# The last three states of the second scan direction taken by channel chunk, with a ring of three flow tiles and the first direction's output products in the loop

**Profiler page.** The page is one execution under the profiler, slowest core; times in us unless marked ns, Lnnn a source line. Parts: engine busy times, 40 slices in busy tenths (PEclk is TensorE's granted clock), DMA queues, the critical chain, the costliest instruction groups (busy, mean ns, idle before and its releaser), DMA issues. The chain is left out here.

```text
span 371.1 us, 6059 instructions; the slowest of 8 cores (365.7 to 371.1 us)
## 1 busy us (share of the span) xinstructions
PE 302.3 (81%) x2433; PEld 173.6 (47%) x2433; DVE 205.0 (55%) x321; ACT 119.2 (32%) x258; POOL 88.6 (24%) x71
## 2 busy tenths in 40 slices
PE   1899997956975868787789899999989849779993
PEld 1764475632432523343367444444544414747562
DVE  5999965899998879999958221112211211110113
ACT  1101153799885656775303210000010000000012
POOL 1000022016699995666602000000000000000000
PEclk9999998955999989999999899999999987998998
DMA  7999601999995080300007999999999999999970
GB/s 185 294 328 230 129 2 45 306 319 340 349 340 213 0 256 2 127 0 0 2 0 224 301 364 317 343 335 341 347 343 348 339 345 333 333 325 343 344 250 24
DMA packets 12180, 86.89 MB, mean 234 GB/s; under 512 B 1596, under 2 KB 2348, under 8 KB 3640
## 3 DMA queue, kind: packets, MB, share of 16 engines
q1 hardware_dynamic: 11996, 86.39, 71.4%
q10 hardware_dynamic: 156, 0.11, 0.1%
HBM read 86.27 MB, written 0.22 MB: 233 GB/s over the span
## 5 line engine op out<-in xcount | busy, mean ns | idle before, releaser
L600 PE MATMUL psum<-flow,ident 128*128 128x432 f32 x128 | 57.8, 577 | 16.1 <-POOL flow L843 15.6
L843 POOL TENSOR_TENSOR flow<-flow,c_row 128x864 f32<-128x864 f32 x31 | 62.4, 2017 | 31.8 <-DVE flow L965 31.3
L965 DVE TENSOR_TENSOR_SCAN flow<-decay,psum 128x864 f32<-128x864 f32 x32 | 62.5, 1953 | 1.1
L1387 DVE TENSOR_TENSOR share<-psum,owner 128x288 f32<-128x288 f32 x16 | 7.3, 457 | 77.6 <-PE psum L1290 77.6
L1341 ACT ACTIVATE ys<-psum 128x192 f32<-128x192 f32 x16 | 5.3, 330 | 139.6 <-PE psum L1282 139.6
L763 ACT ACTIVATE decay<-dt,a_neg 128x280 f32<-128x280 f32 x96 | 43.5, 518 | 16.7 <-DVE flow L965 12.0
L600 PEld LDWEIGHTS psum<-flow,ident 128*128 128x128 f32 x128 | 23.4, 201 | 37.2 <-POOL flow L843 22.1
L951 DVE TENSOR_TENSOR psum<-dtu,psum 128x864 f32<-128x864 f32 x32 | 34.0, 1062 | 6.9 <-PE psum L580 4.3
L1236 PE MATMUL psum<-early_slots,xs 128*16 128x384 f32 x252 | 32.7, 506 | 0.6 <-PEq L1042 0.6
L1369 DVE COPY rows<-psum 128x384 f32<-128x384 f32 x16 | 8.9, 558 | 40.5 <-PE psum L1236 40.5
L1282 PE MATMUL psum<-early_slots,rows 128*32 128x192 f32 x504 | 27.5, 345 | 3.9 <-DMA early_slots<-in_experts 3.9
(11 more groups left out here) (218 smaller groups left out, 397.1 us busy)
## 6 DMA issues: line engine op xcount, KB each, us to landing
early_slots<-in_experts SPq DMA_DIRECT2D x42, 1152.0 KB, 30.0
late_slots<-in_experts SPq DMA_DIRECT2D x12, 1152.0 KB, 22.1
middle_slot<-in_experts SPq DMA_DIRECT2D x6, 1152.0 KB, 29.6
early_slots<-in_x_rest SPq DMA_DIRECT2D x3, 1512.0 KB, 19.7
w_slot<-in_experts SPq DMA_DIRECT2D x2, 1152.0 KB, 36.1
late_slots<-in_experts SPq DMA_DIRECT2D x2, 768.0 KB, 34.9
early_slots<-in_x_rest SPq DMA_DIRECT2D x2, 756.0 KB, 19.7
pack<-in_pack SPq DMA_DIRECT2D x1, 1201.5 KB
```

Of the source, the lines that this page charges most:

```text
L600: last = nc.tensor.matmul(bank(mem, Y_BANK[d] + a, HALF), mem.ident, half(mem.flow[u % FLOWS], a), start=n == 0, stop=n == NS - 1)
L843: nc.gpsimd.tensor_tensor(chunks(mem.flow[u % FLOWS]), chunks(mem.flow[u % FLOWS]), mem.c_row[u % C_ROWS].unsqueeze(1).broadcast_to([128, ...
L965: nc.vector.tensor_tensor_scan(tile[:, order], mem.decay[u % DECAYS][:, order], in_psum()[:, order], 0.0, ALU.mult, ALU.add).then_inc(scan ...
```

**Old kernel.**

| what | value |
|---|---|
| time, median of 3 runs | 374.16 us (371.57 to 374.87) |
| the profiled execution's own time | 372.91 us |
| its span, first to last instruction, slowest core | 371.1 us |
| spans of the eight cores | 365.7 to 371.1 us |
| TensorE busy | 302.3 us (81%) |
| VectorE busy | 205.0 us (55%) |
| ScalarE busy | 119.2 us (32%) |
| GpSimd busy | 88.6 us (24%) |

**Reference program.**

```python
def step(hst, inp):
    u_t, dt_t, B_t, C_t = inp
    dA = jnp.exp(dt_t[:, :, None] * A)
    hst = hst * dA + (dt_t * u_t)[:, :, None] * B_t[:, None, :]
    y = jnp.einsum('bdn,bn->bd', hst, C_t)
    return (hst, y)
...
y = jnp.swapaxes(ys, 0, 1) + u * D
y = y * jax.nn.silu(z)
return y @ out_w.T
...
fwd_out = _mamba(h, mf_in_w, mf_conv_w, mf_conv_b, mf_xproj_w, mf_dt_w, mf_dt_b, mf_A_log, mf_D, mf_out_w)
bwd_out = _mamba(h[:, ::-1], mb_in_w, mb_conv_w, mb_conv_b, mb_xproj_w, mb_dt_w, mb_dt_b, mb_A_log, mb_D, mb_out_w)[:, ::-1]
combined = jnp.concatenate([fwd_out, bwd_out], axis=-1)
return x + combined @ proj_w.T + proj_b
```

**Patch.** Units 29, 30 and 31 no longer are states 13, 14 and 15 of all three chunks. Each is one channel chunk (0, 1, 2) with the three states 14, 15 and 13 side by side in its tile. So chunk 0 of y is whole after unit 29 and chunk 1 after unit 30; VectorE gates by chunk, chunk 0 between the input product and the scan of unit 31, chunk 1 after that scan. These units read B from rows kept in memory, which need three more spreads and three more ScalarE copies (in units 26 to 28), and lie in the fourth flow tile; from unit 24 on the flow ring has three tiles. A chunk unit's product with C reads all three kept C rows, so the first of them, too, starts after the last C row is kept. The last unit's product with C is done one third by GpSimd and two thirds by VectorE. All 16 products that do not need direction two are placed in units 18 to 29. The products of direction two follow chunk by chunk: two of chunk 0 ahead of the adding of unit 30, two behind it, the eight of chunks 1 and 2 behind the adding of unit 31.

```diff
+WHOLE_UNITS = 2 * NS - CH
+LAST_STATES = (14, 15, 13)
+ROWS = ([("c", u) for u in range(27)] + [("b", 0), ("c", 27), ("b", 1), ("c", 28), ("b", 2)] + [("c", u) for u in range(29, 2 * NS)])
+SHORT_RING = 24
+OUTPUT_UNITS = tuple(range(NS + 2, 2 * NS - 2)) + (NS + 4, NS + 7, NS + 10, NS + 12)
...
+        def flow(u):
+
+            return mem.flow[u % FLOWS if u < SHORT_RING else (u - SHORT_RING) % (FLOWS - 1)]
+
+        def flow_before(u):
+
+            return u - FLOWS if u < SHORT_RING + FLOWS - 1 else u - FLOWS + 1
+
+        def row_at(kind, u):
+            return ROWS.index((kind, u))
...
+                def spread_row(kind, u):
+
+                    k = row_at(kind, u)
+                    if k >= 1:
+                        pe.wait_ge(row_kept, k)
+                    if kind == "c":
+                        d, col = u // NS, NS + u % NS
+                    else:
+                        d, col = 1, LAST_STATES[u]
+                    nc.tensor.matmul(bank(mem, C_BANK, T), mem.pick[:, col:col + 1].broadcast_to([SPLIT, 128]), mem.split[d],
+                                     start=True, stop=True).then_inc(row_made, 1)
+
+                def add_y(u):
 
                     d, n = divmod(u, NS)
-                    if u >= 1:
-                        pe.wait_ge(c_kept, u)
-                    nc.tensor.matmul(bank(mem, C_BANK, T), mem.pick[:, NS + n:NS + n + 1].broadcast_to([SPLIT, 128]), mem.split[d],
-                                     start=True, stop=True).then_inc(c_made, 1)
-
-                def add_y(u):
-
-                    d, n = divmod(u, NS)
-                    if u < UNITS - 1:
-                        pe.wait_ge(z_made, u + 1)
+                    pe.wait_ge(z_made, u + 1)
                     for a in range(2):
-                        if u == UNITS - 1:
-
-                            pe.wait_ge(last_z_made, CH - 1 + a)
-                        last = nc.tensor.matmul(bank(mem, Y_BANK[d] + a, HALF), mem.ident, half(mem.flow[u % FLOWS], a), start=n == 0, stop=n == NS - 1)
+                        last = nc.tensor.matmul(bank(mem, Y_BANK[d] + a, HALF), mem.ident, half(flow(u), a), start=n == 0, stop=n == NS - 1,
+                                                skip_group_check=True)
                         if n == NS - 1:
                             last.then_inc(y_whole, 1)
                     if n < NS - 1:
...
+                def add_chunk(u):
+
+                    c = u - WHOLE_UNITS
+                    if u < UNITS - 1:
+                        pe.wait_ge(z_made, u + 1)
+                    else:
+
+                        pe.wait_ge(gated, 2 + c)
+                    for k in range(CH):
+                        if u == UNITS - 1:
+                            if k == 0:
+                                pe.wait_ge(third_z_made, 1)
+                            else:
+                                pe.wait_ge(last_z_made, k)
+                        for a in range(2):
+                            low, high = max(c * T, a * HALF), min((c + 1) * T, (a + 1) * HALF)
+                            if low < high:
+                                at = k * T - c * T
+                                last = nc.tensor.matmul(bank(mem, Y_BANK[1] + a, high - low, 128, low - a * HALF), mem.ident,
+                                                        flow(u)[:, at + low:at + high], start=False, stop=c == a + 1 and k == CH - 1, skip_group_check=True)
+                    last.then_inc(y_whole, 1)
...
-                    pe.wait_ge(gated, 2 * d + (1 if c == 0 else 2))
+                    pe.wait_ge(gated, 3 + c if d == 1 else 1 if c == 0 else 2)
...
                 spread_b(0)
-                spread_c(0)
-                for u in range(UNITS):
-                    if u + 1 < UNITS:
+                spread_row("c", 0)
+                outputs = 0
+                for u in range(UNITS - 1):
+                    if u + 1 < WHOLE_UNITS:
                         spread_b(u + 1)
-                        spread_c(u + 1)
+                    if WHOLE_UNITS - 3 <= u < WHOLE_UNITS:
+                        spread_row("b", u - WHOLE_UNITS + 3)
+                    spread_row("c", u + 1)
                     for k in PE_LAZY.get(u, ()):
                         project_lazy(k)
                     if u == 1:
@@ -652,24 +695,29 @@
                     if u == NS + 1:
 
                         pe.wait_ge(lazy_freed, len(LAZY))
-                    if u > 0:
+                    if u > WHOLE_UNITS:
+                        add_chunk(u - 1)
+                    elif u > 0:
                         add_y(u - 1)
                     if u in SKIP_UNITS:
                         add_skip(*SKIP_UNITS[u])
-                    if NS + 1 < u < UNITS - 1:
-                        first_output(u - NS - 2)
-                add_y(UNITS - 1)
-
-                for k in range(NS - 3, (1 + CH) * NBLK):
-                    first_output(k)
-                for i in range(NBLK):
+                    for _ in range(OUTPUT_UNITS.count(u)):
+                        first_output(outputs)
+                        outputs += 1
+                assert outputs == (1 + CH) * NBLK
+
+                for i in range(2):
                     out_product(1, 0, i)
-                for i in range(NBLK):
-                    for c in range(1, CH):
+                add_chunk(UNITS - 2)
+                for i in range(2, NBLK):
+                    out_product(1, 0, i)
+                add_chunk(UNITS - 1)
+                for c in range(1, CH):
+                    for i in range(NBLK):
                         step = out_product(1, c, i)
-                    if i % 2 == 1:
-
-                        step.then_inc(out_made, 1)
+                        if c == CH - 1 and i % 2 == 1:
+
+                            step.then_inc(out_made, 1)
...
-                    for c in range(CH):
-                        at = (d * CH + c) * NS + n
-                        last = nc.scalar.activation(images(chunk(mem.decay[u % DECAYS], c))[:, :, live], images(chunk(mem.dt[d], c))[:, :, live],
+                    for k in range(CH):
+                        c, state = (k, n) if u < WHOLE_UNITS else (u - WHOLE_UNITS, LAST_STATES[k])
+                        at = (d * CH + c) * NS + state
+                        last = nc.scalar.activation(images(chunk(mem.decay[u % DECAYS], k))[:, :, live], images(chunk(mem.dt[d], c))[:, :, live],
                                                     ACT.Exp, scale=mem.a_neg[:, at:at + 1])
                     last.then_inc(decayed, 1)
...
                 def keep_c(u):
-                    act.wait_ge(c_made, u + 1)
+                    act.wait_ge(row_made, row_at("c", u) + 1)
                     if u >= C_ROWS:
                         act.wait_ge(z_made, u - C_ROWS + 1)
-                    nc.scalar.activation(mem.c_row[u % C_ROWS], bank(mem, C_BANK, T), ACT.Copy).then_inc(c_kept, 1)
+                    nc.scalar.activation(mem.c_row[u % C_ROWS], bank(mem, C_BANK, T), ACT.Copy).then_inc(row_kept, 1)
+
+                def keep_b(k):
+
+                    act.wait_ge(row_made, row_at("b", k) + 1)
+                    act.wait_ge(y_added, SHORT_RING - 1)
+                    nc.scalar.activation(chunk(mem.b_rows, k), bank(mem, C_BANK, T), ACT.Copy).then_inc(row_kept, 1)
...
                     keep_c(u)
+                    if WHOLE_UNITS - 3 <= u < WHOLE_UNITS:
+                        keep_b(u - WHOLE_UNITS + 3)
...
-                    pool.wait_ge(c_kept, u + 1)
-                    nc.gpsimd.tensor_tensor(chunks(mem.flow[u % FLOWS]), chunks(mem.flow[u % FLOWS]),
-                                            mem.c_row[u % C_ROWS].unsqueeze(1).broadcast_to([128, CH, T]), ALU.mult).then_inc(z_made, 1)
+                    if u < WHOLE_UNITS:
+                        pool.wait_ge(row_kept, row_at("c", u) + 1)
+                        nc.gpsimd.tensor_tensor(chunks(flow(u)), chunks(flow(u)),
+                                                mem.c_row[u % C_ROWS].unsqueeze(1).broadcast_to([128, CH, T]), ALU.mult).then_inc(z_made, 1)
+                    else:
+                        pool.wait_ge(row_kept, len(ROWS))
+                        nc.gpsimd.tensor_tensor(flow(u), flow(u), mem.c_rows, ALU.mult).then_inc(z_made, 1)
...
+                pool.wait_ge(scanned, UNITS)
+                tile = chunk(flow(UNITS - 1), 0)
+                nc.gpsimd.tensor_tensor(tile, tile, chunk(mem.c_rows, 0), ALU.mult).then_inc(third_z_made, 1)
...
-                    ve.wait_ge(b_made, u + 1)
                     if u >= 1:
 
                         ve.wait_ge(scanned, u)
-                    row = bank(mem, B_BANK, T).unsqueeze(1).broadcast_to([128, CH, T])
-                    nc.vector.tensor_tensor(chunks(in_psum()), chunks(mem.dtu[d]), row, ALU.mult).then_inc(in_made, 1)
+                    if u < WHOLE_UNITS:
+                        ve.wait_ge(b_made, u + 1)
```

(91 more changed lines are left out.)

**Effect.** About level: a run takes 0.44% more time than it did.

The changed kernel took 375.02 us (median of 20 runs) against 373.42 us of the kernel before in as many; the ratio is 1.0044, with a 95% interval of 1.0026 to 1.0063. It is slower, by about 1.6 us. The profiled execution took 375.3 us, its slowest core spans 373.4 us.

A forecast was written before the change was run, and what follows sets the result against it. VectorE was taken to set the pace at 3.15 us a unit, with a serial tail behind the last scan. Tail 2.6 us shorter, 1.2 to 1.4 us lost, net 1.3: 374.16 - 1.3 = 372.9 us, range 370.6 to 375.0.

The forecast's parts named there:

- the right place and the right chain: Mixer's serial tail after the last scan, 7.5 us, and the late C row's path to the C product of unit 29, 4.7 us.
- the adding of unit 29 ends about 0.8 us after VectorE has the last input product ready: Ahead of the last scan: VectorE waits for this adding and gates for 0.4 us, 1.2 to 1.4 us lost.
- The prediction's own way to slower: Units 29 to 31: row handovers hold up each scan by over 1 us, 4 us against 2.6 gained, about 375.6 us.
- The tail: From last scan to last output product: 4.9 us after the change, 2.6 us less, with 8 output products against 15.
- More rows and copies fit in idle time, and three flow tiles hold no scan up: Units 26 to 28 and the flow ring: extra spreads and copies cost nothing, and the smaller ring delays no scan.
- a saving in the mixer reaches the end: Behind the mixer: weights wait for its end, 38.13 us of the last chain, so its saving should arrive in full.

**Why the prediction was wrong.**

The prediction named the right place and the right chain and foretold a gain of 1.3 us (374.16 to 372.9 us) where 1.6 us were lost (373.42 to 375.02 us).

**The main cause.** The last C row is kept late, so that the C product that needs it starts 2.7 us behind its scan; TensorE is idle for 2.65 us ahead of the adding of chunk 0, and on six of eight cores its clock falls to 1.2 GHz; VectorE waits for that adding ahead of the last scan. With 20 transposes on TensorE in that idle time, and no other work changed, the adding took 1.72 us instead of up to 3.25, and the kernel stood at 0.9967 (0.9943 to 0.9992) of the kernel before instead of 1.0046 (1.0028 to 1.0063). So without the fall of the clock there would have been a gain of about 1.2 us (0.3 to 2.1) and no loss. That gain is not the planned one, as is told below: with the clock held, the stretch from the end of scan 28 to the end of the mixer still took 18.32 us against 17.94 before. With a fourth kept C row and its spread moved up, the idle time fell to 1.04 us, the clock held, and the kernel stood at 0.9944 (0.9908 to 0.9981).

**The step that failed: "the adding of unit 29 ends about 0.8 us after VectorE has the last input product ready".** The prediction laid the chain out rightly, from the C product of unit 28 over its adding, an output product, the spread and the copy of the last C row to the C product of unit 29, but took two of its terms from undisturbed units.
- The C product of unit 28 was put at 2.0 us and took 2.88. The input product of unit 29 has both operands in SBUF, which no input product of the kernel before had, and GpSimd's product, begun 0.05 us after it, took 0.86 us longer. With the B row of unit 28 read from PSUM instead (the right B rows left out), the C product of unit 28 took 2.02 us again, and the input product of unit 31, stretched to 2.48 us in the changed kernel, took 1.06. By the Trainium skill, SBUF — State Buffer, section Who interferes with whom, a VectorE instruction with two SBUF inputs contends with a GpSimd instruction that reads SBUF, and the order of issue decides which of the two is blocked; the trace agrees, with 2.88 us for GpSimd where VectorE came 0.05 us earlier, and 2.48 us for VectorE where GpSimd came 0.44 us earlier.
- The adding of unit 29 got no figure of its own; the 0.8 us leave about 1.5 us for it, less than the 1.72 us of an adding at 2.4 GHz, and it took up to 3.25 us at half clock (1.72 us where the clock held). The prediction asked of each wait whom it delays, and not what it does to TensorE's clock.

Together: the C product of unit 29 began 2.7 us behind its scan and not 1.5. Its adding ended at 186.34 us, 3.7 us and not 0.8 behind the point (182.65) at which the last scan could have started, with the scan before over at 181.53 and an input product of 1.1 us. The last scan started at 186.76 us: 4.1 us lost, not 1.2 to 1.4. On the two cores of the changed kernel whose clock held, 2.7 us were lost (the last two scans start 5.74 us apart instead of 3.08), so the forecast was short by about 1.3 us for the late C row and by another 1.5 us for the clock.

The prediction's own way to slower also came to 4 us lost and 375.6 us, near the measured 375.02. That nearness is luck: it spread the loss over the scans of units 29 to 31, and the scans of units 29 and 30 started 3.09 us behind the ones before them, undisturbed; all of it fell ahead of unit 31.

**The tail was nearly right.** From the last scan to the mixer's end it shrank by 2.1 us (8.48 to 6.38), where 2.6 were foretold. Of that, 0.78 us come from the output products moved into the loop: so much fell away with this move alone in the kernel before. The rest, 1.3 us, is left for the gating by chunk; no run parts it further.

**A gain that nobody had counted.** The diff also turns two waits of VectorE round, and every unit became 0.07 us shorter. Done alone in the kernel before, this gave 0.9971 (0.9950 to 0.9991), and the loop up to unit 28 fell by 1.1 us. So the 1.2 us by which the change gains once its clock is held lie near the forecast 1.3 by chance: in size they are this gain, for what the change saves in the tail (2.1 us) is less than what it loses ahead of the last scan (2.7 us) even at full clock.

**"More rows and copies fit in idle time, and three flow tiles hold no scan up" held** up to unit 30: the scans follow each other every 3.08 to 3.09 us from unit 20 on.

**Where the time went, in sum**, core means of the profiles: the loop 1.0 us shorter, the tail 1.5 us longer (1.8 to 1.9 on the cores whose clock fell), so the mixer +0.3 to +0.5 us. The kernel lost 1.5 to 1.6 us. The other part, about 1 us, lies outside the mixer. It went with the clock: the changed kernel, both times that it was timed, and the one with the B row in PSUM, in which TensorE idled 2.65 us too, had a mean granted clock of 0.941 to 0.944, and all others, the one with transposes among them, 0.949 to 0.952. Look at the stretch from 200 to 216 us, from the routing into the first experts, on the slowest core; the third figure from the end is the granted clock. The kernel before:

```profile
200.00:216.00 16.00, 14.95 (x125) 8.10 (x124) 6.91 (x22) 4.49 (x10) 0.00 (x0) 0.89 1.01 324
```

The changed kernel:

```profile
200.00:216.00 16.00, 15.10 (x108) 8.27 (x108) 6.49 (x22) 3.99 (x9) 0.00 (x0) 0.79 1.00 318
```

The changed kernel, profiled again:

```profile
200.00:216.00 16.00, 15.09 (x108) 8.36 (x108) 6.28 (x18) 4.47 (x9) 0.00 (x0) 0.79 0.94 326
```

The changed kernel with the transposes:

```profile
200.00:216.00 16.00, 14.99 (x124) 7.82 (x122) 6.65 (x22) 3.93 (x9) 0.00 (x0) 0.89 0.98 310
```

A clock of 0.89 over 16 us is a stretch of 3.4 us at 1.2 GHz, and 0.79 one of 6.8 us. Each core shows one of the two, or no fall at all: 6.8 us on 2 of 8 cores of the kernel before, on all 16 in the two profiles of the changed kernel, on 2 of 8 with the transposes, on 4 of 8 with the fourth C row (three more had no fall), on 5 of 8 with the B row in PSUM, and on none of 16 in the two kernels that had one part of the change alone. In the mean of the cores the changed kernel has 2.6 us more at half clock here than the kernel before. An estimate from that: 1.3 us of full-speed work, about what the mixer does not account for. That the transposes took this loss away too fits the ratios and these rows. By what way the changed mixer makes this later stretch longer is not shown and stays open; it is not the fall in the adding by itself, for the four cores of the changed kernel that were spared that fall have the long stretch too. The profiled times behind the mixer, 174.5 us before, 176.3 and 174.8 us for the change, scatter more than the effect.

The weights are still what the end waits for: the chain holds 38 us of waiting for them before and 40 us after. That a saving in the mixer reaches the end is borne out roughly by the fourth C row, whose tail is 2.6 us shorter than the change's in core means, and whose time is less by 1.0% of 372 us, 3.8 us (give or take 1.5 us); it also has 3.0 us less at half clock in the stretch from 200 to 216 us, which by the same estimate is worth 1.5 us.

**What to carry to other kernels.**

When work is moved so that an engine waits for a new reason, ask first whether TensorE is the one that goes idle, and price what follows at either clock; a few products into a bank that nobody reads, or an earlier copy, may be worth more than the move itself. When an operand moves from PSUM to SBUF on VectorE, look at what GpSimd runs at that moment. And read a diff for the order of waits too: 0.07 us a unit added up to 1.1 us in the loop, nearly as much as the whole gain that was forecast.

**What the runs showed of the hardware.**

- TensorE idle for 2.65 us, after work at 2.4 GHz with shorter gaps in it (1.46 us in the changed kernel, 0.6 us with the B row in PSUM), was followed by 1.2 GHz on six of eight cores, and on two not, in both profiles of the changed kernel, and on all eight with the B row in PSUM; behind idle times of 1.04 to 1.46 us the clock held. By the Trainium skill, TensorE: Matmul & The Clock Gate, section What's actually happening, the activity is observed in windows that run freely and do not start with the work; that the same idle time costs one core and spares another agrees with it.
- 128-column float32 transposes, 20 in 2.35 us, in an idle time of that length kept the granted clock at 1.00 on all eight cores.
- Between 200 and 216 us TensorE, busy for 15 us of the 16, ran at 1.2 GHz for 3.4 us or for 6.8 us, and on three cores of one kernel not at all; which of them it was went with the kernel (long on 16 of 16 cores of the changed kernel, on 2 of 8 of the kernel before), through a cause that no run shows.
- A VectorE product with both operands in SBUF (1.07 us alone) and a GpSimd product (2.02 us alone) hold each other up when they meet: 2.88 us for GpSimd where VectorE began first, 2.48 us for VectorE where GpSimd did. A scan, whose data come from SBUF and PSUM, ran beside GpSimd's product in its usual 1.95 us.
- Of two waits ahead of a VectorE instruction, the one for VectorE's own last result written first and the one already met written last, the gap was 0.04 us; the other way round it was 0.11 us.
